# Mean-free values from TensorE products, the state on column strips, the query factor by DMA and GpSimd

### What is the reference?

```python
def _L0_xattn_ref(q, k, v, Wi_w, Wi_b, Wf_w, Wf_b, gn_w, gn_b):     # 8 heads of 32
    ...
    csum = jnp.cumsum(jax.nn.log_sigmoid(ftilde), axis=-1)
    Fmat = csum[..., :, None] - csum[..., None, :]
    mask = jnp.tril(jnp.ones((seq, seq), dtype=bool))
    F_act = jnp.where(mask, Fmat, -jnp.inf)
    Dtilde = F_act + itilde[..., None, :]
    max_d = jnp.max(Dtilde, axis=-1, keepdims=True)
    D = jnp.exp(Dtilde - max_d)
    ...
    Ctilde = jnp.einsum('bhid,bhjd->bhij', qh, kh) * D / TAU
    maxit = jnp.maximum(jnp.abs(jnp.sum(Ctilde, axis=-1, keepdims=True)), jnp.exp(-max_d))
    Htilde = jnp.einsum('bhij,bhjd->bhid', Ctilde, vh) / (maxit + 1e-06)
    x = Htilde.transpose(0, 2, 1, 3).reshape(bs * seq, HEADS, HEAD_DIM)
    mean = jnp.mean(x, axis=-1, keepdims=True)
    var = jnp.var(x, axis=-1, keepdims=True)
    xn = (x - mean) / jnp.sqrt(var + 1e-05)
    out = xn.reshape(bs * seq, DIM) * gn_w + gn_b
    return out.reshape(bs, seq, DIM)
...
# x, ctx_1024: (8, 256, 256) float32
x = x + _L0_xattn_ref(_layernorm(x, axis=-1), ctx_1024, ctx_1024, ...)
x = x + _L0_ffn_ref(_layernorm(x, axis=-1), ...)   # 16 experts of 16 slots, soft dispatch and combine
```

### What was edited?

`VE` is now made by TensorE: the transposed context times a constant 128x128 matrix `HHM` that takes the reference mean off, four products per batch, copied out of PSUM by VectorE (batches 0 and 1, bank 2) or ScalarE (the others, bank 5, shared with the reconstruction). Head means and centring are gone. The state is eight products of 32 columns on the diagonal blocks of a bank zeroed once, copied by ScalarE without a mask. The query factor of batches 1 to 7 is a row of `ROWS` spread over partitions by DMA into `FB` and multiplied by GpSimd; batch 0 keeps the TensorE factor and the VectorE multiply. The context transposes themselves were there before.

```diff
+                if b:
+                    sp.wait_ge(tok_rows, 3 * (b // GB) + 2)
+                    if b >= 3:
+                        sp.wait_ge(qf_sb, b - 1)
+                for k in range(DC if b else 0):
+                    hk = slice(H * (b % GB) + HPC * k, H * (b % GB) + HPC * k + HPC)
+                    sp.dma_start(FB[:, b % 2, k, :],
+                                 ROWS[hk, b // GB, 3, :].unsqueeze(1).to_broadcast([HPC, HD, P])).then_inc(f_in[b % 2], 16)
...
-            def centre(b):
-                pool.wait_ge(v_mean, b + 1)
-                for c in range(NC):
-                    pool.tensor_tensor(VE[:, NC * b + c, :, 0:HD - 1],
-                                       CX[c][:, b].rearrange("p (h v) -> p h v", h=H)[:, :, 0:HD - 1],
-                                       VM[:, NC * b + c].unsqueeze(2).to_broadcast([P, H, HD - 1]),
...
+            def value_matrix():
+
+                hm = HHM[:]
+                pool.memset(hm, -REF_A).then_inc(hh_step, 1)
+                pool.wait_ge(hh_step, 1)
+                pool.affine_select(out=hm, in_=hm, compare_op=ALU.is_gt, fill=HD ** -0.5, base=HD - 1,
+                                   pattern=[[HD, HPC], [0, HD]], channel_multiplier=-1).then_inc(hh_step, 1)
+                pool.wait_ge(hh_step, 2)
+                pool.affine_select(out=hm, in_=hm, compare_op=ALU.is_gt, fill=0.0, base=HD,
+                                   pattern=[[HD, HPC], [0, HD]], channel_multiplier=-1).then_inc(hh_step, 1)
+                pool.wait_ge(hh_step, 3)
+                pool.affine_select(out=hm, in_=hm, compare_op=ALU.is_ge, fill=0.0, base=0,
+                                   pattern=[[-HD, HPC], [0, HD]], channel_multiplier=1).then_inc(hh_step, 1)
+                pool.wait_ge(hh_step, 4)
+                pool.tensor_tensor(hm[:, :, 0:HD - 1], hm[:, :, 0:HD - 1],
+                                   ident[:].rearrange("p (r x) -> p r x", r=HPC)[:, :, 0:HD - 1], ALU.add).then_inc(hh_step, 1)
 
...
+            def qf(b):
+                pool.wait_ge(f_in[b % 2], 16 * DC * ((b + 1) // 2))
+                if b >= 2:
+                    pool.wait_ge(ho_ps, b - 1)
+                pool.tensor_tensor(QF[:, b % 2], QKT[:, NC * b + 1, 0:DC, :], FB[:, b % 2], ALU.mult).then_inc(qf_sb, 1)
...
             for b in range(NB):
-                if b == 0:
-                    centre(2)
                 pool.wait_ge(s_ps, NC * b + NC)
                 residual(b)
                 if b >= 2:
                     head_rs(b - 2)
                 if b + 2 < NB:
                     ev(b + 2)
+                if b + 1 < NB:
+                    if b == 0:
+                        pool.wait_ge(qf_sb, 1)
+                    qf(b + 1)
                 if b >= 3:
                     lnrs(b - 3)
-                if b < 5:
-                    centre(b + 3)
                 if 4 <= b < NB - 1:
                     norm(b - 4)
...
+            def kv(b):
+                act.wait_ge(kv_ps, b + 1)
+                if b == 0:
+                    act.wait_ge(qf_sb, 1)
+                if b >= 2:
+                    act.wait_ge(ho_ps, b - 1)
+                act.copy(KVS[:, b % 2].rearrange("p k v -> p (k v)"), PS[:, 7, 2 * P:4 * P]).then_inc(kv_sb, 1)
+
+            def values(b):
+                act.wait_ge(ve_ps, b + 1)
+                act.copy(VE[:, NC * b:NC * b + NC, :, 0:HD - 1].rearrange("p c h v -> p (c h) v"),
+                         PS[:, 5, :].rearrange("p (n v) -> p n v", v=HD)[:, :, 0:HD - 1]).then_inc(ve_sb, 1)
...
+            kv(0)
             for v in range(NT):
                 b, c = divmod(v, NC)
+                if c == 1 and b + 1 < NB:
+                    kv(b + 1)
                 if v + 2 < NT:
                     decay(v + 2, 0)
+                if c == 1 and b + 2 < NB:
+                    values(b + 2)
...
+            def value_products(b, bank):
+                pe.wait_ge(qk_sb, NC * b + NC)
+                for c in range(NC):
+                    for k in range(DC):
+                        mm = pe.matmul(PS[:, bank, (NC * c + k) * P:(NC * c + k + 1) * P], QKT[:, NC * b + c, DC + k, :],
+                                       HHM[:].rearrange("p r v -> p (r v)"), start=True, stop=True)
+                mm.then_inc(ve_ps, 1)
...
             gates(4)
+            pe.wait_ge(row_step, 1)
+            pe.wait_ge(hh_step, 5)
+            value_products(0, 2)
             qk_transposes(12)
             qk_transposes(13)
             gates(5)
+            pe.wait_ge(ve_sb, 1)
+            value_products(1, 2)
             mu_norms()
             qk_transposes(14)
             qk_transposes(15)
...
+                pe.wait_ge(ve_sb, b + 1)
                 if b == 0:
                     pe.wait_ge(ve_ones, 1)
                     pe.wait_ge(rep_sb, 1)
                     pe.wait_ge(row_step, 9)
-                if b >= 1:
-                    pe.wait_ge(qf_sb, b)
+                    pe.wait_ge(kv_zero, 1)
+                if b == 1:
+                    pe.wait_ge(qf_sb, 1)
                 for hh in range(2):
-                    mm = pe.matmul(PS[:, 7, (2 + hh) * P:(3 + hh) * P],
-                              EK[:, b % 2, hh * HPC:(hh + 1) * HPC, :],
-                              VE[:, NC * b, hh * HPC:(hh + 1) * HPC, :].rearrange("p h v -> p (h v)"),
-                              start=True, stop=True)
+                    for r in range(HPC):
+                        x0 = (2 + hh) * P + HD * r
+                        mm = pe.matmul(PS[HD * r:HD * r + HD, 7, x0:x0 + HD], EK[:, b % 2, hh * HPC + r, :],
+                                       VE[:, NC * b, hh * HPC + r, :], start=True, stop=True)
                 mm.then_inc(kv_ps, 1)
...
                 elif NC * b + c >= 1:
                     pe.wait_ge(hb_sb, NC * b + c)
-                if b == 0 and c == 0:
-                    pe.wait_ge(dec_sb, 4)
+                pe.wait_ge(ve_sb, min(NB, b + c + 3))
                 for hh in range(2):
                     pe.matmul(PS[:, bank, hh * HW:(hh + 1) * HW], HTS[:, b % 2, c, hh, :],
                               RP[:, hh].rearrange("p r x -> p (r x)"), start=True, stop=True)
@@ -1026,6 +1070,13 @@
...
                     pv(b, c)
                 if v + 2 < NT:
                     args(v + 2, 0)
+                if c == 1 and b + 2 < NB:
+                    if b == 0:
+                        pe.wait_ge(dec_sb, 4)
+                        pe.wait_ge(rowsT_sb, 2)
+                    else:
+                        pe.wait_ge(hb_sb, NC * b - 1)
+                    value_products(b + 2, 5)
                 if v:
                     pv(b, c)
                 if b >= 1:
@@ -1034,7 +1085,6 @@
                     args(v + 2, 1)
                 if b + 1 < NB and c == 0:
                     state(b + 1)
-                    factor(b + 1)
...
-            def head_means(b):
-
-                dve.wait_ge(c_in[b], 16 * NC)
-                for c in range(NC):
-                    dve.tensor_reduce(VM[:, NC * b + c], CX[c][:, b].rearrange("p (h v) -> p h v", h=H), AX.X,
-                                      ALU.add).then_inc(v_sum, 1)
-                vm = VM[:, NC * b:NC * b + NC]
-                dve.wait_ge(v_sum, NC * (b + 1))
-                for c in range(NC):
-                    dve.scalar_tensor_tensor(out=VM[:, NC * b + c],
-                                             in0=CX[c][:, b].rearrange("p (h v) -> p h v", h=H)[:, :, HD - 1],
-                                             scalar=-HD ** 0.5, in1=VM[:, NC * b + c], op0=ALU.mult,
-                                             op1=ALU.add).then_inc(v_dif, 1)
-                dve.wait_ge(v_dif, NC * (b + 1))
-                dve.tensor_scalar(vm, vm, 1.0 / (HD - HD ** 0.5), None, ALU.mult).then_inc(v_mean, 1)
+            def values(b):
+                dve.wait_ge(ve_ps, b + 1)
+                dve.tensor_copy(VE[:, NC * b:NC * b + NC, :, 0:HD - 1].rearrange("p c h v -> p (c h) v"),
+                                PS[:, 2, :].rearrange("p (n v) -> p n v", v=HD)[:, :, 0:HD - 1]).then_inc(ve_sb, 1)
...
+            dve.memset(PS[:, 7, 2 * P:4 * P], 0.0).then_inc(kv_zero, 1)
...
             norm(6)
+            values(0)
             norm(7)
             dve.wait_ge(gn_zero, 2)
             gate_rows_b(0)
             gate_rows_c(0)
             floor_mu()
             split_rows(0)
-            head_means(0)
-            head_means(1)
+            values(1)
             token_cols(0)
             gate_rows_a(1)
             unit_mu()
-
-            def kv(b):
-                dve.wait_ge(kv_ps, b + 1)
-                dve.wait_ge(f_ps, b + 1)
-                if b == 0:
-                    dve.wait_ge(const_step, 4)
-                if b >= 2:
-                    dve.wait_ge(ho_ps, b - 1)
-                dve.tensor_tensor(KVS[:, b % 2], PS[:, 7, 2 * P:4 * P].rearrange("p (k v) -> p k v", k=2),
```

(43 more changed lines are left out.)

### What did one profiled run look like?

The page is one execution under the profiler, slowest core; times in us unless marked ns, Lnnn a source line. Parts: engine busy times, 40 slices in busy tenths (PEclk is TensorE's granted clock), DMA queues, the critical chain, the costliest instruction groups (busy, mean ns, idle before and its releaser), DMA issues.

```text
span 185.4 us, 4278 instructions
## 1 busy us (share of the span) xinstructions
PE 161.4 (87%) x1555; PEld 120.2 (65%) x1555; DVE 140.0 (76%) x355; ACT 99.1 (53%) x243; POOL 91.0 (49%) x132
## 2 busy tenths in 40 slices
PE   6689799985999988869999967799799978699993
PEld 2356466662867656538678845689699857476681
DVE  5588899996899999999999887967825811364643
ACT  8743964378465554615576469778758742500000
POOL 5455538683146894798797981752314340000000
PEclk9999999999999999969999999999999999999999
DMA  4899870000010000000000900000000000003324
GB/s 128 254 304 327 173 136 8 5 8 2 23 31 16 12 2 9 0 5 4 0 4 0 222 8 0 4 0 0 0 4 0 2 0 4 0 4 113 113 70 156
DMA packets 14100, 9.95 MB, mean 54 GB/s; under 512 B 5480, under 2 KB 14064, under 8 KB 14080
## 3 DMA queue, kind: packets, MB, share of 16 engines
q1 hardware_dynamic: 14048, 9.68, 19.7%
q10 hardware_dynamic: 32, 0.01, 0.0%
HBM read 7.39 MB, written 2.10 MB: 51 GB/s over the span
## 4 chain that ended last, share of the span: by engine, by line
PE 44%; DVE 27%; issue 9%; POOL 6%; ACT 5%; SPq 3%; DMA 2%; ACTq 0%; POOLq 0%; DVEq 0%
PE PS L1091 8%; PE PS L997 6%; PE PS L1079 4%; PE PS L951 4%; POOL SM L473 3%; PE PS L862 3%; DVE NRM L1313 2%; PE PS L826 2%; PE PS L925 2%; PE PS L908 2%; PE PS L1062 2%; DMA X<-in_x 2%; DVE W L1283 2%; DVE VM L1123 2%; DVE SS L1354 2%
## 5 line engine op out<-in xcount | busy, mean ns | idle before, releaser
L473 POOL TENSOR_TENSOR SM<-SM,neghalf 128x16 f32<-128x16 f32 x8 | 23.5, 2937 | 9.4 <-DVE SM L1305 9.4
L951 PE MATMUL PS<-MU,QKT 128*128 128x256 f32 x64 | 15.3, 381 | 0.7 <-ACT QKT L634 0.6
L590 ACT ACTIVATE D<-PS 128x512 f32<-128x512 f32 x16 | 9.4, 596 | 11.6 <-PE PS L828 10.5
L862 PE MATMUL PS<-QKT 32*128 32x128 f32 x256 | 12.1, 305 | 3.8 <-DVE W L1283 2.0
L826 PE MATMUL PS<-late,identb 128*128 128x512 bf16 x30 | 11.7, 389 | 3.5 <-ACT W L590 2.1
L1091 PE MATMUL PS<-QKT,VE 128*128 128x256 f32 x64 | 14.6, 384 | 0.0
L513 POOL TENSOR_SCALAR QKT<-QKT,DR 128x256 f32<-128x256 f32 x16 | 7.5, 478 | 14.2 <-DVE DR L1363 14.1
L862 PEld LDWEIGHTS PS<-QKT 32*128 32x128 f32 x256 | 9.0, 193 | 8.4 <-DVE W L1283 2.9
L590 ACT ACTIVATE W<-PS 128x512 f32<-128x512 f32 x16 | 9.6, 599 | 8.9 <-PE PS L828 8.5
L1091 PEld LDWEIGHTS PS<-QKT,VE 128*128 128x128 f32 x64 | 11.9, 190 | 2.7 <-DVE QKT L1449 1.2
L951 PEld LDWEIGHTS PS<-MU,QKT 128*128 128x128 f32 x64 | 11.8, 190 | 2.6 <-issue 1.1
(11 more groups left out here) (186 smaller groups left out, 444.4 us busy)
## 6 DMA issues: line engine op xcount, KB each, us to landing
X<-in_x SPq DMA_DIRECT2D x8, 256.0 KB, 4.0
C<-in_ctx SPq DMA_DIRECT2D x16, 128.0 KB, 3.6
W<-in_L_ffn_w SPq DMA_DIRECT2D x4, 512.0 KB, 7.0
out<-QKT SPq DMA_DIRECT2D x7, 256.0 KB, 2.1
MROW<-MHL SPq DMA_DIRECT2D x24, 4.0 KB
MU<-in_L_ffn_mu SPq DMA_DIRECT2D x1, 256.0 KB, 5.9
B2R<-in_L_ffn_b SPq DMA_DIRECT2D x16, 16.0 KB, 1.7
out<-QKT SPq DMA_DIRECT2D x2, 128.0 KB, 1.8
```

What stands on the lines that cost most here:

```text
L473: pool.tensor_tensor(SM[:, u, 4], SM[:, u, 3], neghalf[:], ALU.pow).then_inc(gn_rs, 1)
L590: act.activation(DEC[b % 2][:, c, half:H:2, :], PS[:, arg_bank(v, half), :].rearrange("p (h i) -> p h i", h=HPC), ACT.Exp).then_inc(dec_sb, 1)
L862: mm = pe.matmul(PS[:, r, hh * P:(hh + 1) * P], QKT[rows, v, DC + hh, :], QKT[rows, v, hh, :], start=True, stop=True)
L951: mm = pe.matmul(PS[:, 1, c * ES:(c + 1) * ES], XNT[:, b % 2, k, c * P:(c + 1) * P], MU[:, k], start=(k == 0), stop=(k == DC - 1))
```

### How long did it take before?

| what | us |
|---|---|
| median of 3 runs (lowest, highest) | 188.35 (187.62, 189.59) |
| profiled execution, its own time | 187.12 |
| its span | 185.4 |
| TensorE busy | 161.4 (87%) |
| VectorE busy | 140.0 (76%) |
| ScalarE busy | 99.1 (53%) |
| GpSimd busy | 91.0 (49%) |

### What was predicted before the run?

VectorE was taken to bound the loop from 60 to 80 us, TensorE from 80 to 98. Gains of 3.4, 1.4 and 0.6 us (5.4) less losses of 2.9 gave 2.5 saved: 185.9 us, range 182.5 to 188.8.

### Did it help?

The kernel now needs 4.5% more time.

The changed kernel takes 197.66 us (median, 196.1 to 199.08) against 188.57 us before: a ratio of 1.045, interval 1.0382 to 1.0518. It is 9.1 us slower, where 2.5 us less was forecast. The profiled execution took 197.95 us, with a span of 195.8; its mean granted clock was 0.939, against 0.991 before.

What follows compares the result with a forecast made beforehand.

Steps and rivals of the forecast that it cites:

- VectorE at 7.6 us a batch: Attention loop: VectorE loses state copy, query factor and head means, about 2.1 of 9.7 us per batch, leaving 7.6.
- The clock: Attention loop, 80 to 98 us, mean granted clock 0.91: a TensorE that stops idling earlier gains 1.4 us from the dip.
- The start: Before the first scores at 32.88 us: two sets of value products cost 1.8 us; GpSimd mask building delays normalisations some tenths.
- The products' price and TensorE's batch: Attention loop: value products take TensorE an estimated 0.9 us in all; its floor rises from about 7.5 to 7.8 a batch.
- the 3.4 us forecast: Attention loop: two batches that fill nearly 20 us take 8.2 us each, saving 3.4 us.
- its floor: TensorE in the attention loop: least time rises from about 7.5 to 7.8 us a batch.
- the first batches: First batches of the kernel: pay about 0.5 us more, counted among the losses.
- The way to the other side: Shared PSUM bank: value products, ScalarE copies and reconstruction stall TensorE 0.7 us more in six batches; time about 189.5 us.

Runs made afterwards that it cites:

- value products and strips alone: Changed kernel with the query factor of all batches back on TensorE and VectorE, state copied by VectorE, no FB spreads; value products and column strips stay: 189.11 us, 1.0105.

### Why was the prediction wrong?

**The main cause is the query factor's multiply on GpSimd.** Moved back to VectorE, with everything else of the change kept, it brought the kernel from 197.66 to 189.81 us: 7.9 of the 9.1 us lost (as ratios to the kernel before, from 1.045 to 1.0078, about 7 us). With the second-bias loads moved behind all gate rows, the same move brought it from 192.99 to 185.61 us. This is its price together with the value products: without them, and with those loads late, the kernel with the multiply on GpSimd took 188.93 us, 0.8% over the kernel before. The forecast counted 0.41 us a batch that VectorE would save by giving it away and priced nothing on GpSimd. It stood between the keys and the power that VectorE's layer norm waits for. In the changed kernel, VectorE first and GpSimd below (start, duration, idle time before and its releaser):

```profile
94.47 1.10 DVE L1343 TENSOR_TENSOR NRM<-HB,SM 128x512 f32<-128x512 f32 x1
95.60 1.11 DVE L1349 TENSOR_TENSOR Q<-NRM,X 128x512 f32<-128x512 f32 x1
97.30 0.88 DVE L1379 SCALAR_TENSOR_TENSOR QKT<-QKT,SS,BET 128x256 f32<-128x256 f32 x2 [0.59 <-POOL SS L498]
98.09 1.22 DVE L1313 TENSOR_TENSOR D<-PS,D 128x1024 f32<-128x1024 f32 x1
```

```profile
91.52 2.91 POOL L487 TENSOR_TENSOR SM<-SM,neghalf 128x16 f32<-128x16 f32 x1 [0.75 <-DVE SM L1335]
94.40 0.62 POOL L475 TENSOR_TENSOR EK<-C,TT 128x256 f32<-128x256 f32 x1
94.97 1.18 POOL L481 TENSOR_TENSOR QF<-QKT,FB 128x256 f32<-128x256 f32 x1
96.11 1.15 POOL L498 TENSOR_TENSOR SS<-SS,neghalf 128x2 f32<-128x2 f32 x1
```

And with the multiply on VectorE:

```profile
88.70 0.43 DVE L1297 TENSOR_TENSOR QF<-QKT,FB 128x256 f32<-128x256 f32 x1 [0.28 <-DMA FB<-ROWS]
89.04 1.22 DVE L1306 TENSOR_TENSOR D<-PS,D 128x1024 f32<-128x1024 f32 x1
90.18 0.68 DVE L1336 TENSOR_TENSOR NRM<-HB,SM 128x512 f32<-128x512 f32 x1
90.89 0.69 DVE L1342 TENSOR_TENSOR Q<-NRM,X 128x512 f32<-128x512 f32 x1
91.50 0.87 DVE L1372 SCALAR_TENSOR_TENSOR QKT<-QKT,SS,BET 128x256 f32<-128x256 f32 x2
```

```profile
86.62 2.91 POOL L481 TENSOR_TENSOR SM<-SM,neghalf 128x16 f32<-128x16 f32 x1 [0.75 <-DVE SM L1328]
89.50 0.62 POOL L475 TENSOR_TENSOR EK<-C,TT 128x256 f32<-128x256 f32 x1
90.08 0.70 POOL L492 TENSOR_TENSOR SS<-SS,neghalf 128x2 f32<-128x2 f32 x1
```

On GpSimd the multiply takes 1.18 us and the power behind it ends at 97.26 us, so VectorE's normalisation waits 0.59 us. Beside GpSimd's keys and multiply, VectorE's two full-width operations take 1.10 and 1.11 us; with the multiply on VectorE, beside the short power, 0.68 and 0.69. So in each of two batches (the wait of 0.59 us occurs twice) 0.42 + 0.42 + 0.59 = 1.43 us came back on VectorE for 0.41 us given away.

The lengthening is not new in itself. In the kernel before, beside GpSimd's centring, the two operations took 0.98 and 1.78 us, and 0.68 and 0.69 where the centring was over (from 88.10 us):

```profile
69.78 0.98 DVE L1313 TENSOR_TENSOR NRM<-HB,SM 128x512 f32<-128x512 f32 x1
70.80 1.78 DVE L1319 TENSOR_TENSOR Q<-NRM,X 128x512 f32<-128x512 f32 x1
```

The change took the centring away and put the multiply there. No run placed the multiply on GpSimd behind the power, so its place in GpSimd's order and its work beside VectorE are not separated. The Trainium skill, in GPSIMD Engine Reference, section 1 (Specifications), says that GpSimd's SBUF interfaces are shared with VectorE, with contention where a VectorE instruction has two SBUF inputs; the two operations are such, and the traces agree.

**VectorE at 7.6 us a batch: this step failed.** VectorE and GpSimd wait on each other in a ring (norm power 2.91, keys 0.62, multiply, layer-norm power, then VectorE's normalisation, score product and head statistics) of 9.2 us and then 8.8: score products start at 84.02, 93.24 and 102.06 us. TensorE needs 8.2. VectorE is therefore later by 1.0 and 0.6 us, and at the end TensorE waits:

```profile
103.33 0.73 PE L906 MATMUL PS<-QKT 32*128 32x128 f32 x16
...
107.21 0.99 PE L948 MATMUL PS<-QF,KVS 128*128 128x128 f32 x4 [1.59 <-DVE W L1313]
```

It waits 1.59 us, and from 107 to 119 us its granted clock is 0.57. With the multiply on VectorE nothing waits there, the clock from 98 to 119 us is 1.00, and the time from the last scores to the end is 88.0 us instead of 92.5. There a batch takes VectorE 8.19 us (89.04 less 80.85), of which it is idle 0.65: 7.5 us of work with the multiply in it. So the subtraction that gave 7.6 was sound, and what failed was the assumption that GpSimd could take the multiply at no price to VectorE.

**The SP queue: not looked at, the second cause.** The forecast took the spreads of the query factor (FB) as free. Fourteen of them, 0.56 us each to issue, stand in the queue that carries the gate rows, and around the second-bias loads, which then took 12.42 us instead of 8.66. TensorE waited 3.30 us for the rows of batch 4, and the 8.8 us behind were granted 0.51. GpSimd's multiply, too, waited 4.0 us in two places for its spreads. With the second-bias loads issued after all rows the kernel took 192.99 us, 4.7 less (as ratios from 1.045 to 1.0313, about 2.6 us). Unused spreads in the kernel before cost it 3.9 us (ratio 1.0188), and 0.0 us once those loads were out of the way. With both repairs the kernel took 185.61 us, 12.1 below the change as made and close to 7.9 + 4.7. That is 1.2% faster than the kernel before (interval 0.3% to 2.2%), about the gain that was forecast.

**The clock: wrong way round.** A gain of 1.4 us was counted, since TensorE would idle less. It idled more at two places, and each was followed by a stretch at 1.2 GHz. Between the scores of blocks 7 and 10, the stall for the gate rows and the stretch from 68 to 77 us cost 7.1 us against the kernel with the multiply on VectorE. In its traced execution that kernel escaped the stall by luck: the gate rows were late there too (issued from 62.26 us, against 56.38 in the kernel before), but a stretch at 1.2 GHz from 47 to 57 us had already made TensorE 3.2 us later. So of the 8.6 us between the two traced executions 4.5 lie on the multiply's own path, behind the last scores and with the lower clock there included, and how much of the rest belongs to the multiply and how much to where the clock fell is not settled. The cause of the early stretch is open as well: with the query factor back on TensorE and VectorE and the state copied by VectorE, TensorE waited 0.85 us for ScalarE near 45 us instead of 1.89, and the clock stayed at 1.00 through the loop. The Trainium skill, in TensorE: Matmul & The Clock Gate, Part 1, names 1.2 and 2.4 GHz as the two levels and calls low activity the reason for the lower; the granted 0.51 behind the stall agrees.

**The start: right in its total, by luck.** 1.8 us for two sets of value products was forecast, and some tenths for the mask building on GpSimd; the first scores start at 34.71 us instead of 32.88. But building `HHM` on GpSimd (9.51 to 11.48 us) held a normalisation back, and TensorE's transposes behind it started at 13.06 us instead of 12.12: 0.94 us. The first set of products then filled a wait of TensorE for ScalarE (1.05 us before, 0.33 after) and cost nothing, and the second cost 0.9.

**The products' price and TensorE's batch: right, the early batches mis-sized.** A set takes 0.89 us (0.9 forecast); four score groups at full clock take 16.4 us (83.08 to 99.47) against 19.87 in the busy middle of the kernel before, the 3.4 us forecast. TensorE has no wait in these 16.4 us, so 8.2 us is its own need for a batch, where 7.8 was put down as its floor. But 0.5 us was set down for the first batches. With value products and strips alone the scores of blocks 3 and 7 lie 18.6 us apart instead of 16.4: 2.2 us, in a stretch where TensorE was the limit already. That kernel took 189.11 us, 1.1 us more than before (ratio 1.0105).

**The way to the other side: named wrongly.** The danger named was a PSUM bank shared by value products and reconstruction, which was to stall TensorE by 0.7 us in each of six batches and give about 189.5 us (its own numbers add up to 185.9 + 4.2 = 190.1). From 34 to 115 us TensorE has no wait for that bank's copies.

### What carries over to other kernels?

Before work is moved off a busy engine, price it where it lands: its length there, who waits for what stands behind it, and which instructions of the engine it left run beside it. Before a DMA is added, read that queue's issues as an engine's timeline, with what stands in it ahead of the next transfer that TensorE waits for. A small wait of TensorE has to be counted with the stretch at the lower clock that may follow it.

### What did the runs show of the hardware?

- The issue time of DMAs depends on what else was put into the queue: sixteen equal loads took 8.66 us to issue in the kernel before, and 11.13 us in it with spreads added that nobody read.
- A VectorE operation on 128x512 f32 with both inputs in SBUF took 0.68 us beside a short GpSimd operation and 1.10 us beside GpSimd's products of 128x256. One of these, GpSimd's multiply, took from 0.73 to 1.19 us in its seven executions in the changed kernel.
- A wait of 1.9 us for ScalarE's table loads near 44 us was followed by a stretch at 1.2 GHz in the changed kernel, and one of 1.8 us at the same place in the kernel before was not. The length of the wait does not tell these two apart.
